# An attention stage whose last values product moves into the next batch

### What does this kernel compute?

```python
def xattn(query, ctx):                   # query: layernorm(x), (16, 64, 512); ctx: (16, 512, 512)
    Q = split_heads(query @ Wq + bq)     # 16 heads of 32
    K = split_heads(ctx @ Wk + bk)
    V = split_heads(ctx @ Wv + bv)
    attn = softmax(einsum('bhqd,bhkd->bhqk', Q, K) / sqrt(32))
    context = einsum('bhqk,bhkd->bhqd', attn, V)
    return merge_heads(context) @ Wo + bo

x = x + xattn(layernorm(x), ctx_1024)
x = x + mamba(layernorm(x))              # state space block
x = x + moe(layernorm(x))                # 8 experts, top 2
```

### What was edited?

Wo and the context rows of batches 2 and 3 are asked for in the first block. The zero fill is cut into 16 parts, one behind each later request for context rows and the rest behind the last. On TensorE the values product of the last pair is issued in the next batch, behind that batch's first scores and first projection; the last batch keeps its own at the end. On VectorE the row maximum of the next pair and the copy of the turned probabilities come ahead of K's lower half and of the context's lower half, and the division by the row sums moves behind the first copy of the next batch.

```diff
@@ -194,6 +194,7 @@
             KS = sb("K_stacked", [P, NP, CK], F32R)
             V = sb("V", [P, 2, KC, D])
             QD = sb("Q_doubled", [P, NP, TOK])
+            Wo = sb("Wo", [P, KD, D])
             head_of = sb("head_parity", [P, 2])
             bias = {n: sb(n, [P, KD]) for n in ("bq", "bk", "bv")}
             bqs = sb("bq_scaled", [P, KD])
@@ -306,6 +307,11 @@
                                 :, HT * h:HT * h + HT, :]).then_inc(x_parts[h], 16)
                         sp.dma_start(Wq[:, :, :], a["L0_xattn_Wq"].rearrange("(k p) n -> p k n", p=P)).then_inc(wq_in, 16)
                         sp.dma_start(ctxs[:, 1, :, :], ctx_d[1].rearrange("(k p) d -> p k d", p=P)).then_inc(ctx_in[1], 16)
+                        sp.dma_start(Wo[:, :, :], a["L0_xattn_Wo"].rearrange("(k p) n -> p k n", p=P)).then_inc(o_in, 16)
+                        for b in range(2):
+                            sp.wait_ge(t_mm, KD * (b + 1))
+                            sp.dma_start(ctxs[:, b, :, :], ctx_d[b + 2].rearrange(
+                                "(k p) d -> p k d", p=P)).then_inc(ctx_in[b], 16)
 
                     @block.gpsimd
                     def _(pl):
@@ -435,7 +441,6 @@
                         for j in range(KD):
                             ctx_low(dve, 1, 1, j)
 
-            Wo = sb("Wo", [P, KD, D])
             qs = sb("q_blocks_HL", [P, NP, 2, P], F32R)
             prob = sb("prob", [P, 2, CK])
             probT = sb("probT", [P, 2, KC, P])
@@ -454,6 +459,7 @@
             ct_mm, ct_cp = sem("context_turned"), sem("contextT_copied")
             y_mm, y_add = sem("wo_done"), sem("x_added")
             xbo = sem("bo_added")
+            ZR = NS * P // B
 
             def q_part(g, h):
 
@@ -465,16 +471,21 @@
             with nc.Block() as block:
                 @block.sync
                 def _(sp):
-                    sp.dma_start(Wo[:, :, :], a["L0_xattn_Wo"].rearrange("(k p) n -> p k n", p=P)).then_inc(o_in, 16)
+                    def zero_rows(i):
+
+                        sp.dma_start(xs_d[ds(i * ZR, ZR), :].rearrange("(s p) d -> p s d", s=2),
+                                     zeros[0:ZR // 2, :].unsqueeze(1).to_broadcast([ZR // 2, 2, D])
+                                     ).then_inc(xs_zero, 16)
                     sp.wait_ge(z_ok, 1)
-                    sp.dma_start(xs_d.rearrange("(s p) d -> p s d", p=P),
-                                 zeros[:, :].unsqueeze(1).to_broadcast([P, NS, D])).then_inc(xs_zero, 16)
-                    with sp.Fori(0, NT - 1) as t:
+                    with sp.Fori(0, NT - 2) as t:
                         for b in range(2):
-                            sp.wait_ge(t_mm, KD * (2 * t + b + 1))
-                            sp.dma_start(ctxs[:, b, :, :], ctx_d[ds(2 * t + b + 2, 1)].rearrange(
+                            sp.wait_ge(t_mm, KD * (2 * t + b + 3))
+                            sp.dma_start(ctxs[:, b, :, :], ctx_d[ds(2 * t + b + 4, 1)].rearrange(
                                 "g (k p) d -> p (g k) d", p=P)).then_inc(ctx_in[b], 16)
-                    sp.wait_ge(xs_zero, 16)
+                            zero_rows(2 * t + b)
+                    for i in range(2 * (NT - 2), B):
+                        zero_rows(i)
+                    sp.wait_ge(xs_zero, 16 * B)
 
                 @block.gpsimd
                 def _(pl):
@@ -515,12 +526,14 @@
                                            start=(k == 0), stop=(k == KC - 1))
                         mm.then_inc(o_mm, 1)
 
-                    def batch(g, b, nxt, nxt2, fin=None):
+                    def batch(g, b, nxt, nxt2, fin=None, first=False):
 
                         scores(g, b, 0)
                         for u in range(NP):
                             if nxt:
                                 project(pe, g + 1, 1 - b, u)
+                            if u == 0 and not first:
+                                values(g - 1, 1 - b, NP - 1)
                             if fin is not None and u == 1:
                                 turn_context(fin)
                             if fin is not None and u == 3:
@@ -532,7 +545,6 @@
                             turn_probs(g, u)
                             if u:
                                 values(g, b, u - 1)
-                        values(g, b, NP - 1)
 
                     def turn_context(t):
                         pe.wait_ge(c_cp, 2 + 4 * (t + 1))
@@ -549,13 +561,14 @@
                         mm.then_inc(y_mm, 1)
 
                     pe.wait_ge(o_in, 16)
-                    batch(0, 0, True, True)
+                    batch(0, 0, True, True, first=True)
                     batch(1, 1, True, True)
                     with pe.Fori(0, NT - 2) as i:
                         batch(2 * i + 2, 0, True, True, fin=i)
                         batch(2 * i + 3, 1, True, True)
                     batch(B - 2, 0, True, False, fin=NT - 2)
                     batch(B - 1, 1, False, False)
+                    values(B - 1, 1, NP - 1)
                     turn_context(NT - 1)
                     output(NT - 1)
 
@@ -640,17 +653,21 @@
                         for u in range(NP):
                             if u == 0 and not first:
                                 q_low(g, 1)
+                            if u + 1 < NP:
+                                row_max(g, b, u + 1)
+                            copy_probs(g, u)
+                            if u == 0 and not first:
+                                context(g - 1, 1 - b)
                             if nxt and u >= KD:
                                 k_low(dve, g + 1, u)
-                            if u + 1 < NP:
-                                row_max(g, b, u + 1)
                             if nxt2 and u % 2 == 0:
                                 ctx_low(dve, g + 2, b, u // 2)
-                            copy_probs(g, u)
                             if nxt and u == 5:
                                 q_low(g + 1, 0)
                             if fin is not None and u == 4:
                                 finish(fin)
+
+                    def context(g, b):
                         dve.wait_ge(s_exp, 2 + NP * (g + 1))
                         c.link(dve.reciprocal(rinv[:, b, :], rsum[:, b, :]))
                         dve.wait_ge(o_mm, 2 + NP * (g + 1))
@@ -679,6 +696,7 @@
                         c.leave(NT - 2)
                     batch(B - 2, 0, True, False, fin=NT - 2)
                     batch(B - 1, 1, False, False)
+                    context(B - 1, 1)
                     finish(NT - 1)
 
         def store_x():
```

### Where does the old version spend its time?

How to read it: one execution, slowest core, us unless ns; L and a number is a source line. 1 busy time by engine, 2 the same in 40 slices (tenths; PEclk the granted TensorE clock), 3 DMA queues, 4 the chain that set the end, 5 groups by cost and what they waited for, 6 DMA issues and landing times. The chain is left out here.

```text
span 2016.2 us, 26953 instructions
## 1 busy us (share of the span) xinstructions
PE 1722.8 (85%) x7634; PEld 1299.8 (64%) x7634; DVE 1393.2 (69%) x2420; ACT 1078.5 (53%) x1945; POOL 523.3 (26%) x696
## 2 busy tenths in 40 slices
PE   6689999999999998669889889888870999999992
PEld 5378787787778776446447547534350788888881
DVE  5144444455545445249999999999952899999993
ACT  3534343444334333456656656655520788888881
POOL 0200000000000000328768768767723000000003
PEclk9889999999999998779969969969965999999996
DMA  4320000001000000432202202200004355363104
GB/s 151 126 78 22 22 21 21 21 21 42 21 21 21 0 0 1 120 126 63 98 8 63 101 5 63 85 1 1 1 1 183 136 198 206 127 240 134 63 27 136
DMA packets 83984, 139.72 MB, mean 69 GB/s; under 512 B 8064, under 2 KB 40976, under 8 KB 83904
## 3 DMA queue, kind: packets, MB, share of 16 engines
q1 hardware_dynamic: 78448, 121.27, 17.5%
q0 software_dynamic: 5456, 17.54, 2.7%
HBM read 214.69 MB, written 18.48 MB: 116 GB/s over the span
## 5 line engine op out<-in xcount | busy, mean ns | idle before, releaser
L940 PE MATMUL bankY<-state_C,ident 128*128 128x256 f32 x1024 | 364.7, 457 | 81.6 <-POOL state_C L859 79.3
L859 POOL TENSOR_TENSOR state_C<-state,BC_rows 128x256 f32<-128x256 f32 x512 | 390.0, 762 | 168.9 <-DVE state L1141 159.2
L1141 DVE TENSOR_TENSOR_SCAN state<-dA,bank_dx 128x256 f32<-128x256 f32 x512 | 346.2, 676 | 13.1 <-DVE bank_dx L1099 8.1
L940 PEld LDWEIGHTS bankY<-state_C,ident 128*128 128x128 f32 x1024 | 188.3, 211 | 236.7 <-POOL state_C L859 193.8
L1027 ACT ACTIVATE dA<-delta,channel_params 128x252 f32<-128x252 f32 x512 | 248.2, 502 | 130.6 <-DVE state L1141 128.5
L245 PE MATMUL bankJ<-Wv_HL,ctxT_HL 128*128 128x512 f32 x768 | 213.7, 433 | 1.5 <-DVE ctxT_HL L258 1.5
L1099 DVE TENSOR_TENSOR bank_dx<-bank_dx,BC_rows 128x256 f32<-128x256 f32 x512 | 211.6, 413 | 1.1
L629 DVE TENSOR_REDUCE neg_max<-bankS 128x1 f32<-128x512 f32 x128 | 88.5, 692 | 173.7 <-PE bankS L496 167.0
L578 ACT ACTIVATE prob<-bankS,neg_max 128x512 f32<-128x512 f32 x128 | 88.1, 688 | 216.1 <-DVE neg_max L629 216.1
L245 PE MATMUL bankJ<-ctxT_HL,Wk_HL 128*128 128x512 f32 x768 | 192.1, 399 | 0.0
L832 POOL DMA_DIRECT2D channel_params<-in_L_attn_A_log x1 | 0.9, 908 | 730.8 <-POOLq L126 730.8
(11 more groups left out here) (195 smaller groups left out, 2828.0 us busy)
## 6 DMA issues: line engine op xcount, KB each, us to landing
Ve<-in_L_ffn_V SPq DMA_DIRECT2D x23, 2048.0 KB
We<-in_L_ffn_W SPq DMA_DIRECT2D x23, 2048.0 KB
Woe<-in_L_ffn_W_out SPq DMA_DIRECT2D x23, 2048.0 KB
ctx_rows<-in_ctx SPq DMA_DIRECT2D x16, 1024.0 KB, 5.1
Win<-in_L_attn_W_in SPq DMA_DIRECT2D x64, 256.0 KB, 3.0
BC_rows<-bc_scratch SPq DMA_DIRECT2D x16, 1024.0 KB, 10.7
slot_rows_scratch<-zeros SPq DMA_DIRECT2D x1, 5888.0 KB, 21.9
slot_rows<-slot_rows_scratch SPq DMA_DIRECT2D x23, 256.0 KB, 2.7
```

The lines of the kernel that those rows point to most:

```text
L859: pl.tensor_tensor(hc[:, n % 4, :], hs[:, n % 4, :], BC[:, q % 2, 1, n, :], ALU.mult).then_inc(hc_ok, 1)
L940: pe.matmul(bankY[j % 2][:, 0:QT], ident[:, :], hc[:, n % 4, :], start=(n == 0), stop=(n == N - 1)).then_inc(y_mm, 1)
L1141: dve.tensor_tensor_scan(hs[:, n % 4, :], dA[:, i % NA, :], bx[i % NX], 0.0, ALU.mult, ALU.add).then_inc(sc, 1)
```

### How fast was the old version?

| | before |
|---|---|
| median of 3 runs | 2017.73 us (2017.16 to 2019.33) |
| profiled execution, its time | 2017.81 us |
| its span | 2016.2 us |
| mean granted TensorE clock | 0.902 |
| busy TensorE / VectorE / ScalarE / GpSimd, share of the span | 85% / 69% / 53% / 26% |
| busy TensorE from 60 to 105 us | 23.59 of 45 us, clock 0.82 |
| busy TensorE from 330 to 420 us | 85.43 of 90 us, clock 0.95 |
| busy VectorE and ScalarE from 330 to 420 us | 44.95 and 36.96 of 90 us |

### What was expected?

TensorE was taken to set the pace in the attention, with one regular gap at each batch's end. 2017.7 - 55 (boundaries) - 13 (start) = 1950 us, the fill costing nothing; range 1938 to 1966 us.

### Faster or slower?

The edit saved 4.3% of the run time.

The kernel after takes 1930.23 us (median of 4 runs, 1930.01 to 1931.34) against 2018.39 us before (median of 4 runs, one more than ahead of the prediction): a ratio of 0.9565 with a 95% interval of 0.9548 to 0.9581. The forecast was 1950 us with a range from 1938 to 1966: right in direction and in the places, 20 us short in size. The profiled execution took 1930.11 us, its span 1928.5 us, the mean granted TensorE clock went from 0.902 to 0.932.

What follows compares the result with a forecast made beforehand.

Steps and rivals of the forecast that it cites:

- The place and the remedy: Attention, batch's end: last values product waits for the copy behind K's lower half; moving both closes 31.6 us in 15 gaps.
- The price of a boundary: Attention, each batch's end: 2.1 us idle, 1.5 us slow projection, some 0.2 us softmax; 3.8 us each, 55 us in all.
- an earlier softmax: Attention, each batch boundary: the softmax comes earlier, worth some 0.2 us of the 3.8 us.
- The last boundary: End of the last batch: no projection to hide the product behind, so boundaries count as 14 and a half.
- The start: Attention's start: Wo and context rows arrive early, first turned probabilities at 94.3 us against about 107.8; worth 13 us.
- The fill in parts: Zero fill cut into parts: rides in idle DMA time and costs nothing.
- The way to a slower kernel: K's lower half, last on VectorE, frees projection banks late: 91 us lost, time about 2040 us; slower: 0.03.

### Why was the prediction right in its mechanism and too small in its size?

**The main cause.** At the end of each batch TensorE stood idle for 2.1 us, waiting for a copy that stood behind K's lower half on VectorE, and its granted clock fell behind all 14 gaps between the first batch's last projection and the fifteenth's. Closing the gap gave 69.28 us over these 14 boundaries between batches, 4.95 us each. Eight matmuls whose result nobody reads, put into each gap of the kernel before with the wait kept, brought back 31.58 us of it through the clock alone (granted clock 1.00 over the boundary, projection behind it 2.90 us); the other 37.70 us are the waiting. The split is from one execution of each kernel; in the medians the filling brought 29.1 us. After the change TensorE is busy 90.00 of every 90 us there, at a clock of 1.00.

**The place and the remedy: right.** The prediction named the copy behind K's lower half as what TensorE waited for. The values product moved alone took 1948.71 us, VectorE's order changed alone 1947.91 us, against 2016.50 us for the kernel before on that chip. Either half alone closes the gap. That they overlap so far was not foreseen, and does not change the sum. The product moved alone keeps a short wait of 0.2 us ahead of the gap's place, and its 14 boundaries take 6.34 us longer than in the kernel with the whole change; the order changed alone keeps none, and they take 2.09 us longer.

**The price of a boundary, 3.8 us: this is the step that failed.** It was read at one boundary, where the projection took 4.50 us instead of 3.00, as 2.1 us idle, 1.5 us of slow clock and 0.2 us for an earlier softmax. Two of its terms were too small.

- The clock was priced at 1.5 us per boundary; it cost 31.58 / 14 = 2.26 us: 1.6 us at eight boundaries and 2.9 to 3.2 us at six, read against the kernel with filled gaps. At those six the slow clock held the values product and the scores (1.9 to 2.0 and 1.2 us instead of 1.1 and 0.7) and the projection as well (4.5 to 4.9 us instead of 2.9). The boundary chosen was of the cheaper kind: the stretch from the product to the second projection took 7.0 us at a clock of 0.76, and at a later boundary 8.6 us at 0.61.
- The gap was priced at 2.3 us, the idle time as listed and 0.2 us; it cost 37.70 / 14 = 2.69 us. At the boundary that was read, the product behind the gap starts 3.10 us after the one ahead of it, where inside a batch 0.81 us pass from a product to what follows: 2.29 us for 2.10 us of listed idle time. A second wait ahead of the gap, listed with 0.19 us, goes with the change too; from the last projection to the turn of the last pair's probabilities it took 3.19 us before and 2.85 us after, 0.34 us more.

With 4.95 us for 14 boundaries the sum would have been 69 us here and not 14 x 3.8 = 53 us. Of the 16 us between them, 10.6 are the clock's and 5.5 the gap's.

**The last boundary: too small.** It was counted as half a boundary, 1.9 us, as no projection is there to hide the product behind. It and the end gave 3.38 us. The product moved alone does wait there for 1.71 us, but with the copy early on VectorE TensorE does not wait for it there either.

**The start, 13 us: right, a little small.** It was worked out as the first turned probabilities beginning at 94.3 us in place of about 107.8; they began at 95.78 in place of 108.03, 12.25 us earlier, since GpSimd's additions, for which the first row maximum waits, ended later (row maximum at 94.22 us instead of 92.89). Two DMA waits of 11.08 and 12.46 us went, and the first exponential, held by GpSimd's additions, kept most of the first from counting, as was predicted. The second projection of batch 0 starts 12.55 us earlier, 96.19 us instead of 108.74; it also runs at full clock (3.00 instead of 4.93 us), which the prediction had left out. Together 14.49 us.

**The fill in parts: free, as predicted.** With only Wo and the context rows of batches 2 and 3 asked for in the first block, and the fill cut into parts, the start is 14.51 us earlier, and no wait for a DMA shows in the attention behind it. That kernel took 1992.01 us, 24.5 us less than before in place of some 14. Its gaps are as long as before (2.10 us), but the clock stayed up behind three of them and fell less behind others, which gave 12.27 us in its trace. Why the clock fell less there stays open. With the gaps closed this part isn't there to be had: in the changed kernel the start gave 14.49 us.

**The way to a slower kernel did not come.** K's lower half, now behind the copy on VectorE, could have held the projections, at a price of 91 us. TensorE shows no idle time there in the kernel after, from 105 to 690 us, from the first batch's projections to the last.

**The sum.** Predicted 55 + 13 = 68 us; measured 69.28 + 3.38 + 14.49 = 87.15 us in the trace, 88.2 us in the medians.

### What carries over to other kernels?

Price a repeated gap over all its occurrences, from the same instruction ahead of it to the same instruction behind it, and not from one of them: here the boundary that was read gave 1.5 us of clock where the mean of 14 was 2.26. A short wait on TensorE can cost more than twice its listed idle time when the clock falls behind it (4.95 us per boundary here, 2.10 us of it listed at the gap and 0.19 us ahead of it), and filling the gap with matmuls that nobody reads separates the two. When a change brings two remedies, ask whether they close the same gap; here each alone brought nearly all that this gap was worth (62.9 and 67.2 of 69.28 us), and the simpler one, another order on VectorE, would have done for it.

### What did the runs show of the hardware that was not expected?

A gap of 2.10 us on TensorE has no fixed price. Behind equal gaps the granted clock over the next 7 to 8 us was 1.00, 0.76 or 0.58 in one and the same execution (of the kernel where only the requests for Wo and the rows and the fill were changed), and the projection behind it took 2.90, 4.50 or 4.93 us. What decides between them within a kernel was not tried; TensorE's work ahead of the gaps is the same from batch to batch but for the output product in every second one.

The Trainium skill, in "TensorE: Matmul & The Clock Gate", section "What's actually happening", says that the check on TensorE's activity runs freely and does not begin anew with a kernel. Equal gaps with three outcomes agree with that. The scatter of the runs doesn't settle it: 7.2 us between the runs of that kernel (1987.92 to 1995.14 us), which has the gaps, but 4.6 us with VectorE's order changed alone (1943.77 to 1948.32 us), which has none, and 2.2 us between the first four of the kernel before (2017.16 to 2019.33 us), which has them. That what decides is where a gap falls in that check is an inference and not shown.

Work can make a kernel faster: eight matmuls more in each batch but the last, whose result is never read, took 29.1 us off (1987.40 us against 2016.50).
